# Four conditional layers in split fp32: the masked layer's base weights added by a GpSimd DMA instead of by VectorE

**Profile.** One profiled execution on the slowest core, in us unless ns is written; L12 is line 12 of the kernel. 1 busy time (PEld: TensorE's weight loads), 2 busy tenths in 40 slices (PEclk: granted clock), 3 DMA queues, 4 the chain that ended last, 5 costly groups with the idle time before them and its releaser, 6 DMA issues.

```text
span 788.4 us, 11444 instructions
## 1 busy us (share of the span) xinstructions
PE 761.5 (97%) x3968; PEld 649.0 (82%) x3968; DVE 560.4 (71%) x625; ACT 359.1 (46%) x426; POOL 32.7 (4%) x64
## 2 busy tenths in 40 slices
PE   2999999999999999999999999999999999999998
PEld 2888888788888888778888888878888888887886
DVE  4778778873587877886548878788556786788831
ACT  5545455551354645544234544555324463545510
POOL 1100000002200000000210000000031000000000
PEclk9999999999999999999999999999999999999999
DMA  9995135524966313633697622461288733256111
GB/s 330 345 323 182 55 113 166 208 80 138 411 220 242 114 68 118 213 113 93 224 361 229 217 80 84 134 225 69 93 325 331 255 121 106 80 157 208 42 53 53
DMA packets 44956, 137.60 MB, mean 175 GB/s; under 512 B 7048, under 2 KB 9096, under 8 KB 44936
## 3 DMA queue, kind: packets, MB, share of 16 engines
q1 hardware_dynamic: 38664, 118.51, 44.0%
q0 software_dynamic: 5120, 16.80, 6.1%
q10 hardware_dynamic: 1152, 2.10, 0.8%
HBM read 128.99 MB, written 8.39 MB: 174 GB/s over the span
## 4 chain that ended last, share of the span: by engine, by line
PE 80%; DVE 10%; issue 5%; ACT 3%; DMA 1%; ACTq 0%; SPq 0%; DVEq 0%
PE own_bank L585 20%; PE own_bank L586 10%; PE own_bank L597 7%; PE own_bank L598 7%; PE bank L598 7%; PE bank L597 7%; PE bank L599 7%; PE own_bank L599 7%; DVE w_lo L388 5%; PE bank L641 4%; ACT raw L255 3%; DVE resid L426 2%; DVE resid L418 2%; DVE raw L399 2%; PE own_bank L650 1%
## 5 line engine op out<-in xcount | busy, mean ns | idle before, releaser
L585 PE MATMUL own_bank<-act,w_hi 128*128 128x512 f32 x1024 | 364.3, 400 | 23.7 <-DVE w_lo L388 13.9
L388 DVE TENSOR_TENSOR w_lo<-raw,w_hi 128x1024 fp32r<-128x1024 f32 x192 | 233.7, 1221 | 96.6 <-ACT w_hi L251 82.3
L586 PE MATMUL own_bank<-act,w_lo 128*128 128x256 f32 x1024 | 287.9, 281 | 0.0
L585 PEld LDWEIGHTS own_bank<-act,w_hi 128*128 128x128 f32 x1024 | 193.1, 189 | 74.8 <-DVE w_lo L388 28.2
L586 PEld LDWEIGHTS own_bank<-act,w_lo 128*128 128x128 f32 x1024 | 194.6, 190 | 0.0
L251 ACT ACTIVATE w_hi<-raw 128x1024 fp32r<-128x1024 f32 x128 | 133.0, 1052 | 126.3 <-PE own_bank L599 40.2
L267 ACT ACTIVATE act<-resid 128x512 fp32r<-128x512 f32 x96 | 60.7, 632 | 210.8 <-DVE resid L426 164.4
L388 DVE TENSOR_TENSOR act<-resid,act 128x512 fp32r<-128x512 f32 x104 | 71.6, 691 | 61.5 <-ACT act L267 55.9
L597 PE MATMUL own_bank<-act,w_hi 128*128 128x512 f32 x256 | 100.1, 391 | 0.0
L598 PE MATMUL own_bank<-act,w_hi 128*128 128x512 f32 x256 | 100.0, 391 | 0.0
L598 PE MATMUL bank<-act,w_hi 128*128 128x512 f32 x256 | 99.8, 390 | 0.0
(11 more groups left out here) (33 smaller groups left out, 435.6 us busy)
## 6 DMA issues: line engine op xcount, KB each, us to landing
raw<-w_dram SPq DMA_DIRECT2D x128, 512.0 KB, 5.7
raw<-mask_dram SPq DMA_DIRECT2D x64, 512.0 KB, 3.3
lora_b_raw<-lb_dram SPq DMA_DIRECT2D x128, 64.0 KB, 2.2
lora_b_raw<-x_dram SPq DMA_DIRECT2D x24, 256.0 KB, 2.7
out_dram<-resid POOLq DMA_DIRECT2D x24, 256.0 KB, 5.3
resid<-x_dram POOLq DMA_DIRECT2D x24, 256.0 KB, 6.6
w_sb<-w_dram POOLq DMA_DIRECT2D x8, 512.0 KB, 8.2
resid<-x_dram ACTq DMA_DIRECT2D x8, 256.0 KB, 4.7
```

Of the source, the lines that this page charges most:

```text
L388: return nc.vector.tensor_tensor(dst, src[0], src[1], ALU.subtract)
L585: nc.tensor.matmul(both, hi, act[0][:, x:x + 2 * TOKENS], start=(k == 0), stop=False)
L586: last = nc.tensor.matmul(main, lo, act[0][:, x:x + TOKENS], start=False, stop=(k == KT - 1))
```

**Old kernel.**

| what | value |
|---|---|
| median of three runs | 790.93 us (789.98 to 791.92) |
| profiled execution | 789.97 us, span 788.4 us |
| TensorE busy | 761.5 us, 97% |
| VectorE busy | 560.4 us, 71% |
| ScalarE busy | 359.1 us, 46% |
| GpSimd busy | 32.7 us, 4% |
| merge (L399, VectorE) | x64, 81.1 us, 1282 ns each |
| sign (L255, ScalarE) | x64, 66.1 us, 1045 ns each |
| rounding of a merged unit (L262, ScalarE) | x64, 65.6 us, 1048 ns each |
| residue of a unit (L388, VectorE) | x192, 233.7 us, 1221 ns each |
| granted TensorE clock | full in all 40 slices |
| HBM read, written | 128.99 MB, 8.39 MB |

**Reference program.**

```python
x = x + einsum('bsi,boi->bso', x, L0_weight[ids0])                      # a weight matrix per batch
x = x + einsum('bti,oi->bto', x, L1_W) + L1_b + 2.0 * lora(x, ids1)      # one shared matrix, rank 16 addition
sign = 2 * mask - 1                                                      # mask: int32, 8 x 1024 x 1024
x = x + einsum('bsi,oi->bso', x, L2_W) + L2_b \
      + einsum('bsi,bio->bso', x, sign) * coeff[:, None, None]           # a matrix per batch: W + coeff * sign
x = x + einsum('bsd,od->bso', x, L3_W) + L3_b + lora(x, ids3)
```

**Patch.** The masked layer's `merge` leaves VectorE. ScalarE's `sign` now multiplies by a scale of 2 * coeff and adds a shift of -coeff for each batch, so that the slot holds coeff * sign; two small VectorE instructions per pair make these columns. GpSimd then issues, for each unit, a DMA of the w2 unit from HBM into the slot with `accum_op=ALU.add`. `merged_hi` waits for the semaphore of that DMA, one for each slot. The resident copy of w2 and its eight loads go away, while each w2 unit is now read twice per pair. GpSimd's loop over the pairs is unrolled in the program; its output stores and residual loads follow the pair's merges.

```diff
--- before.py
+++ after.py
@@ -60,7 +60,6 @@
 
         act = [sb(f"act{s}", [P, KT * 2 * N], F32R) for s in range(2)]
         resid = sb("resid", [P, OT * N], F32)
-        w2_sb = sb("w2_sb", [P, OT * UNIT], F32)
         raw = sb("raw", [P, RAW * UNIT], F32)
         raw_mask = raw[:, :].bitcast(I32)
         w_hi = sb("w_hi", [P, RING * UNIT], F32R)
@@ -74,6 +73,9 @@
         lora_h = sb("lora_h", [P, N], F32R)
         bias = sb("bias", [P, 3 * OT], F32)
         coeff_sb = sb("coeff_sb", [P, BATCHES], F32)
+
+        mask_scale = sb("mask_scale", [P, PAIR], F32)
+        mask_shift = sb("mask_shift", [P, PAIR], F32)
         pair_ids = sb("pair_ids", [1, 3 * PAIR], I32)
         warm = sb("warm", [P, 2], F32)
         own_banks = [ctx.enter_context(nc.psum_tensor(f"own_bank{j}", [P, 2 * N], F32)) for j in range(OWN_BANKS)]
@@ -86,14 +88,14 @@
         stage_loaded = [sem(f"stage_loaded{s}") for s in range(STAGE)]
         first_loaded = [sem(f"first_loaded{k}") for k in range(KT)]
         resid_loaded = [sem(f"resid_loaded{k}") for k in range(KT)]
-        w2_loaded = sem("w2_loaded")
+        scaled_ready = sem("scaled_ready")
         warm_ready = sem("warm_ready")
         lora_loaded = sem("lora_loaded")
         w_hi_ready = sem("w_hi_ready")
         w_ready = sem("w_ready")
         units_done = sem("units_done")
         sign_ready = sem("sign_ready")
-        merged_ready = sem("merged_ready")
+        merged_ready = [sem(f"merged_ready{s}") for s in range(RAW)]
         tile_done = sem("tile_done")
         tile_drained = sem("tile_drained")
         main_summed = sem("main_summed")
@@ -216,26 +218,31 @@
             def next_residual(p, o):
 
                 pool.wait_ge(stored[o], 16 * (p + 1))
-                pool.dma_start(tile(resid, o), x[bass.ds((p + 1) * KT + o, 1), :, :].rearrange(
-                    "a p n -> (a p) n")).then_inc(resid_loaded[o], 16)
+                pool.dma_start(tile(resid, o), x[(p + 1) * KT + o, :, :]).then_inc(resid_loaded[o], 16)
 
             pool.dma_start(coeff_sb[:, :], coeff).then_inc(consts_loaded, 16)
             for n, b in enumerate((b1, b2, b3)):
                 pool.dma_start(bias[:, n * OT:(n + 1) * OT], b).then_inc(consts_loaded, 16)
-            for o in range(OT):
-
-                pool.wait_ge(w_ready, RAW + RING + o + 1)
-                pool.dma_start(w2_sb[:, o * UNIT:(o + 1) * UNIT], w2[o, :, :]).then_inc(w2_loaded, 16)
-            with pool.Fori(0, PAIRS - 1) as p:
+            def merge(p, m):
+
+                pool.wait_ge(sign_ready, OWN_UNITS * p + m + 1)
+                pool.dma_start(raw_slot(raw, m), w2[m // PAIR, :, :], accum_op=ALU.add).then_inc(
+                    merged_ready[m % RAW], 16)
+
+            for p in range(PAIRS - 1):
+                for m in range(OWN_UNITS):
+                    merge(p, m)
                 for o in range(OT):
 
                     pool.wait_ge(tile_drained, PAIR_TILES * p + o + DRAINED0 + 3 * OT + 1)
-                    pool.dma_start(out[bass.ds(p * OT + o, 1), :, :].rearrange("a p n -> (a p) n"),
+                    pool.dma_start(out[p * OT + o, :, :],
                                    tile(resid, o)).then_inc(stored[o], 16)
                     if o >= 2:
                         next_residual(p, o - 2)
                 for o in range(OT - 2, OT):
                     next_residual(p, o)
+            for m in range(OWN_UNITS):
+                merge(PAIRS - 1, m)
 
 
         @block.scalar
@@ -252,12 +259,15 @@
 
             def sign(p, m):
                 wait_loaded(p, PHASE_UNITS + m)
-                nc.scalar.activation(raw_slot(raw, m), raw_slot(raw_mask, m), ACT.Copy,
-                                     scale=2.0, bias=-1.0).then_inc(sign_ready, 1)
+                if m == 0:
+                    act_e.wait_ge(scaled_ready, p + 1)
+                b = slice(m % PAIR, m % PAIR + 1)
+                nc.scalar.activation(raw_slot(raw, m), raw_slot(raw_mask, m), ACT.Identity,
+                                     scale=mask_scale[:, b], bias=mask_shift[:, b]).then_inc(sign_ready, 1)
 
             def merged_hi(p, m):
 
-                act_e.wait_ge(merged_ready, OWN_UNITS * p + m + 1)
+                act_e.wait_ge(merged_ready[m % RAW], 16 * (OWN_UNITS // RAW * p + m // RAW + 1))
                 act_e.wait_ge(units_done, PAIR_UNITS * p + PHASE_UNITS + m + 1)
                 nc.scalar.activation(slot(w_hi, m), raw_slot(raw, m), ACT.Copy).then_inc(w_hi_ready, 1)
 
@@ -392,14 +402,6 @@
                 dve.wait_ge(w_hi_ready, PAIR_UNITS * p + u + 1)
                 minus_hi(slot(w_lo, u), (raw_slot(raw, u), slot(w_hi, u).bitcast(F32))).then_inc(w_ready, 1)
 
-            def merge(p, m):
-
-                dve.wait_ge(sign_ready, OWN_UNITS * p + m + 1)
-                o, b = m // PAIR, m % PAIR
-                nc.vector.scalar_tensor_tensor(
-                    raw_slot(raw, m), raw_slot(raw, m), coeff_sb[:, bass.ds(PAIR * p + b, 1)],
-                    w2_sb[:, o * UNIT:(o + 1) * UNIT], ALU.mult, ALU.add).then_inc(merged_ready, 1)
-
             def merged_lo(p, m):
                 weight_lo(p, PHASE_UNITS + m)
 
@@ -476,35 +478,23 @@
                 base = OWN_UNITS
                 lora_lo(p, 0, LORA_SCALE[1])
 
-                dve.wait_ge(w2_loaded, 16 * OT)
-                merge(p, 0)
-                merge(p, 1)
                 weight_lo(p, base + 4)
-                merge(p, 2)
-                merge(p, 3)
                 weight_lo(p, base + 5)
-                merge(p, 4)
                 weight_lo(p, base + 6)
                 h_lo(p, 0)
-                merge(p, 5)
                 weight_lo(p, base + 7)
                 for o in range(RING):
                     sum_tile(p, 1, o)
                     if o:
                         result_lo(p, 1, o - 1)
                 result_lo(p, 1, RING - 1)
-                merge(p, 6)
-                merge(p, 7)
                 for o in range(RING, OT - 1):
                     merged_lo(p, o - RING)
                     sum_tile(p, 1, o)
                     result_lo(p, 1, o)
-                    if o > RING:
-                        merge(p, o + 3)
                 sum_tile(p, 1, OT - 1)
                 result_lo(p, 1, OT - 1)
                 merged_lo(p, 3)
-                merge(p, 10)
 
             def layer2(p):
                 base = PHASE_UNITS + OWN_UNITS
@@ -514,8 +504,6 @@
                     merged_lo(p, RING + 2 * n + 1)
                     sum_cross(p, 2, n)
                     result_lo(p, 2, n)
-                    if n < 5:
-                        merge(p, 11 + n)
                 for n in range(2):
                     weight_lo(p, base + 2 * n)
                     sum_main(p, 2, OT - 2 + n)
@@ -544,6 +532,9 @@
             def pair(p, first, last):
 
                 dve.wait_ge(consts_loaded, 4 * 16)
+                pair_coeff = coeff_sb[:, bass.ds(PAIR * p, PAIR)]
+                nc.vector.tensor_scalar(mask_scale[:, :], pair_coeff, 2.0, None, ALU.mult)
+                nc.vector.tensor_scalar(mask_shift[:, :], pair_coeff, -1.0, None, ALU.mult).then_inc(scaled_ready, 1)
                 layer0(p, first)
                 layer1(p)
                 layer2(p)
```

**Estimate beforehand.** The prediction took TensorE, busy 97% of the span, as the bound, so almost any added wait lengthens the kernel. It summed 790.9 + 39 (waits) - 4 (loop gain) = 826 us, range 804 to 852.

**Effect.** Slower: a run takes 3.5% more time than it did.

The changed kernel takes 818.86 us (median of four runs, 816.72 to 821.29) against 791.42 us for the kernel before on the same chip: a ratio of 1.035, 95% interval 1.0316 to 1.0384, 27.4 us slower. The profiled execution of the changed kernel is the longest of its four (821.29 us, span 819.5 us) and that of before the shortest of its own (789.98 us in the same group of runs), so the two traces lie 31.1 us apart, 3.7 us more than the medians.

A forecast was written before the change was run, and what follows sets the result against it.

The forecast's parts named there:

- Slower, through latency on the path and not through bandwidth: Masked layer: the adding transfers add latency that makes TensorE wait, 39 us in four pairs; chance of slower 0.92.
- The place: Masked layer, VectorE: the cross sum behind unit 15's residue frees the bank at 348 us, against 338.2 before.
- The transfer's time: GpSimd's adding transfer of 512 KB: 10 us, between 8.2 (plain load) and 11.5 us (plus 3.3 for reading the slot).
- Which unit is where: ScalarE's signs at 319.33, 325.79 and 332.26 us in the kernel before, taken as units 13, 14 and 15.
- Unit 13 late: Masked layer: unit 13 comes at 330.4 us, its cross sum ends 1.6 us late, unit 15's sign ends at 335.0.
- 39 us of waits: TensorE stands still for about 9.8 us per pair behind unit 15's cross sum, 39 us in four pairs.
- two side figures: Kernel time by transfer time: about 807 us if it takes 7.5 us, about 855 us if it takes 14 us.
- The gain of 4 us in the loop: VectorE's loop of 6.47 us per tile: removing merges gives back about 0.3 us each, about 4 us in all.
- the twelve of the sum: Turns of the masked layer's loop counted for the gain: three tiles in each of four pairs.
- The rival, 787 us if the transfer fitted into the lead of the roundings: Transfer lands within about 1 us for unit 15, only the loop's gain stays: 787 us; chance of faster 0.05.

**Why the prediction was right, and where it was not.**

The main cause of the 27.4 us: in each of the four pairs the last two units of the masked layer are signed too late for a transfer of some 7 us. Before, VectorE's merge took 1.3 us behind a unit's sign, and ScalarE began to round unit 15, the last, 1.4 us after it had signed it (signed until 339.76 us, rounded from 341.19 in the second pair); unit 14 had a lead of 6.4 us between the two. The adding DMAs of unit 15 landed 6.8 to 7.3 us after issue and those of unit 14 after 8.4 to 9.1 us, so the units' roundings, residues and the cross sum behind them all slid, and TensorE stood still for 6.0 to 6.4 us once per pair where it had waited about 0.6 us. Of the 31.1 us between the two traces, 20.8 are longer waits and 10.3 are longer matmuls, behind these waits at a lower granted clock. With units 14 and 15 back on VectorE and the other 56 adding transfers kept, the kernel took 790.74 us, 0.999 of before (0.9976 to 1.0003).

- **Slower, through latency on the path and not through bandwidth: right.** The forecast was 826 us with a range of 804 to 852; measured 818.86. With all 64 transfers and every byte kept but the last signs made one turn of the loop (one output tile) earlier, the time was 797.03 us, so the traffic itself (29 MB more read) is at most a small part.
- **The place: right.** The forecast named the cross sum that stands behind the last unit's residue in VectorE's order. The chain of waits after the change runs through exactly these: sign, transfer, rounding, residue, cross sum, TensorE. The forecast had nothing of unit 14, which comes late as well (below).
- **The transfer's time: mis-sized.** It was taken as 10 us, between a contended plain load by GpSimd (8.2 us) and that plus a second pass. The transfers landed in 6.8 us at the median, 5.2 at least. The eight plain loads that the estimate started from were issued at 22.9 to 41.2 us and landed in 5.0 to 11.1 us, in a stretch where the DMA engines moved 307 GB/s; the same plain 512 KB transfer from the same queue in the masked layer landed in 4.5 us. So the 8.2 us are most likely the load of the opening and not the price of the queue. The adding did cost, 2.3 us at the median, within what the forecast put on it (up to 3.3).
- **Which unit is where: read one turn too early.** The forecast numbered the signs at 319.33, 325.79 and 332.26 us of the kernel before as units 13, 14 and 15. They are 12, 13 and 14; the last sign of the pair is at 338.72, and the bank that the forecast called free at 338.2 for unit 15's tile is the one of 344.6 (cross sum from 343.93, 0.68 long). Since every turn repeats the same pattern, the distances that the sum used hardly changed (1.4 us of lead for unit 15 where 0.9 was read), so it cost nothing that shows here. Counting back from the stage's last sign shows it.
- **Unit 13 late: wrong.** The forecast let unit 13's transfer push the sign of unit 15 back by 1.6 us. That followed from its 10 us. In the second pair of the changed kernel unit 13 had 7.2 us between its sign and its rounding, its add landed 6.6 us after issue, just in time, and the cross sums before the long wait kept their turn of 6.40 us. Together these two steps, the transfer's time and unit 13, made the wait 9.8 us longer per pair in the forecast, where the chip made it 5.5 us longer.
- **The clock: missing from the sum.** In the 6 us behind each long wait the granted clock was 0.68, 0.51, 0.71 and 0.56 in the mean, and TensorE's busy time grew by 10.3 us in all. In the three kernels that kept the signs' new form and whose waits stayed at 1.6 us or less (the last signs a turn earlier, the last two units back on VectorE, the adding transfers left out) the busy time was 761.7 to 763.2 us, against 761.5 before.
- **The number: near by luck in part.** The missing clock term and the waits that were sized too long partly cancelled: the forecast had 39 us of waits and no clock, the two traces show 20.8 and 10.3 us. With the measured 6.8 us for the transfer the forecast's own working gives 790.9 + 4 x 4.95 - 4 = 806.7 us, 12 us below what was measured. Its two side figures are slightly off as well: its working gives 810 us for 7.5 us and 858 us for 14 us, where it wrote 807 and 855.
- **The gain of 4 us in the loop: right for the merge, wrong for the change.** Leaving the merges out of the kernel before, with nothing in their place, gave 786.12 us against 791.37, so 5.3 us, with a turn of 6.22 in place of 6.47 us; the 0.3 us per merge were nearly right and the turns that count were a few more than the twelve of the sum. But the change also lengthened ScalarE's sign from 1045 to 1233 ns, in the same loop, and the forecast had no term for it: the change as a whole won 0.07 us per turn. The changed kernel without its adding transfers had a turn of 6.40 us and took 789.43 us. The Trainium skill, "ScalarE: Activation LUTs" (in the section What ACT_TABLE_LOAD costs), gives about 93 ns more for each per-partition operand of an activation. By that figure an estimate for two of them is 186 ns, and the trace, with 188 ns, agrees; the activation's function changed in the same edit, and no run here takes the two apart.
- **The rival, 787 us if the transfer fitted into the lead of the roundings: did not occur.** Even a plain write of the same 512 KB, at 4.5 us, left waits of 2.9 to 4.1 us per pair and 809.22 us.

It was not the very last unit alone. With only unit 15 back on VectorE the kernel still took 806.07 us: unit 14 had a lead of 6.4 us before, and its adding transfer took longer than that. In the second pair of the changed kernel it took 9.1 us, in a stretch where the DMA engines moved 335 GB/s and the next layer's weights were being loaded (from 338.5 us on). The six adds before it, issued at 304.4 to 335.8 us, took 5.3, 5.4, 6.8, 5.3, 7.8 and 6.6 us. That the next layer's loads are what stretches unit 14's is read from these rows and was not tried apart; they are not the only thing that can, as the add of 7.8 us was over before they began.

**What to carry to other kernels.**

When work moves from a fast engine to a DMA, look at the last item of each stage, not at the average: with 56 of the 64 transfers the kernel was as fast as before (0.999), and with the other eight it was 27 us slower. Measure the distance from "operand ready" to "needed" per item in the trace of before and compare it with the landing time of a transfer in that very stretch; where the distance is short, issue the producer a turn earlier or leave those items on the engine. Count a long wait of TensorE about half as much again, since the granted clock behind it is the lower one for a while: four waits of 2.9 to 4.1 us (14.2 us, with plain transfers in place of adding ones) lengthened the matmuls by 8.4 us, four of 6.0 to 6.4 us (24.5 us) by 10.3 us. And read every operand that the edit adds to an instruction inside the loop.

**What the runs showed of the hardware.**

- An adding DMA of 512 KB from HBM into an SBUF slot landed in 6.8 us at the median (5.2 to 12.3), a plain one from the same queue at the same places in 4.5 us (3.3 to 8.4). The adding one held the 16 DMA engines for 22 us more of engine time, 1.4 us when spread over them. GpSimd's own instruction took 860 against 528 ns. The Trainium skill, "DMA: Bandwidth & Descriptors" (section Anatomy of one DMA, SWDGE (gpsimd) path), fits 2.0 us + bytes / 436 GB/s for a DMA that GpSimd issues; as an estimate that is 3.2 us for a plain transfer of this size. The shortest plain one here, 3.3 us, agrees, and the adding ones lie above it by 2 us or more.
- Waits of TensorE of up to 1.6 us left the mean granted clock at 0.998 to 1.00 (the kernel with the last signs a turn earlier). One wait per pair of 3.0 to 3.5 us went with a mean of 0.989 to 0.994, one of 6.0 to 6.4 us with 0.981 to 0.985.
- ScalarE's activation over 128 x 1024 took 1045 ns with constant scale and shift and 1233 ns with both as per-partition columns and the function `Identity` in place of `Copy`.
